# New cyclic order of the calls on TensorE, ScalarE, VectorE and GpSimd in the attention units of a fused transformer kernel, and 20 start fillers for 14

**Profiler page.** The page is one execution under the profiler, slowest core; times in us unless marked ns, Lnnn a source line. Parts: engine busy times, 40 slices in busy tenths (PEclk is TensorE's granted clock), DMA queues, the critical chain, the costliest instruction groups (busy, mean ns, idle before and its releaser), DMA issues.

```text
span 470.2 us, 23415 instructions; the slowest of 8 cores (461.9 to 470.2 us)
## 1 busy us (share of the span) xinstructions
PE 423.5 (90%) x8870; PEld 322.5 (69%) x8870; DVE 394.8 (84%) x1418; ACT 376.5 (80%) x1476; POOL 287.7 (61%) x438
## 2 busy tenths in 40 slices
PE   7988999999999979889898988898988989898986
PEld 3775567687777757767676766777776767676654
DVE  5775898988899957899998999998999998999823
ACT  3573577979798947989989898989899998989755
POOL 1355887764677744487775768775878755665200
PEclk9787888888888857999999999999999999999999
DMA  7700222231121210222231212401222310000100
GB/s 184 227 3 1 57 60 68 59 115 40 52 66 58 79 68 20 59 59 59 59 123 42 59 58 61 135 29 43 60 59 75 116 31 26 26 27 24 28 2 19
DMA packets 22863, 28.61 MB, mean 61 GB/s; under 512 B 4192, under 2 KB 20960, under 8 KB 22752
## 3 DMA queue, kind: packets, MB, share of 16 engines
q1 hardware_dynamic: 22464, 26.77, 19.3%
q10 hardware_dynamic: 288, 0.33, 0.2%
HBM read 18.24 MB, written 0.20 MB: 39 GB/s over the span
## 4 chain that ended last, share of the span: by engine, by line
PE 60%; ACT 22%; issue 10%; DVE 7%; POOL 0%; ACTq 0%; DVEq 0%
PE PS L648 10%; PE PS L668 9%; PE PS L417 8%; ACT L912 8%; PE PS L554 6%; PE PS L567 6%; PE PS L597 4%; ACT heads L885 4%; PE PS L699 2%; PE PS L582 2%; PE PS L620 2%; ACT pe L860 2%; ACT sq L835 2%; ACT gate L908 2%; PE PS L584 1%
## 5 line engine op out<-in xcount | busy, mean ns | idle before, releaser
L1239 POOL TENSOR_TENSOR rsum<-rt 128x256 f32<-128x256 f32 (+1 forms) x144 | 100.4, 717 | 65.2 <-DVE rt L1075 42.7
L1227 POOL TENSOR_TENSOR sq_lo<-sq 128x256 bf16<-128x256 f32 (+1 forms) x144 | 91.0, 640 | 56.9 <-ACT sq L835 56.2
L860 ACT ACTIVATE pe<-sh,rn 128x64 f32<-128x64 f32 x288 | 96.7, 336 | 1.8
L885 ACT ACTIVATE heads<-PS 64x128 f32<-64x128 f32 (+1 forms) x288 | 75.3, 262 | 19.3 <-PE PS L648 15.3
L554 PE MATMUL PS<-xs,w_qkv 128*128 128x128 bf16 (+1 forms) x864 | 70.2, 222 | 0.0
L835 ACT ACTIVATE sq<-PS 128x256 f32<-128x256 f32 (+1 forms) x144 | 52.9, 368 | 21.0 <-PE PS L554 18.8
L417 PE MATMUL PS<-filler 128*128 128x512 bf16 x164 | 60.8, 424 | 7.4 <-ACT heads L885 5.9
L648 PEld LDWEIGHTS PS<-pT,v_before 32*128 32x128 bf16 x1584 | 43.9, 94 | 33.7 <-issue 24.6
L648 PE MATMUL PS<-pT,v_before 32*128 32x64 bf16 x1584 | 65.4, 192 | 0.7 <-ACT heads L885 0.6
L648 PE MATMUL PS<-pT,v_own 32*128 32x64 bf16 x1584 | 64.0, 191 | 0.0
L1064 DVE STREAM_SHUFFLE partner<-PS 128x256 f32<-128x256 f32 (+1 forms) x144 | 60.8, 422 | 0.0
(11 more groups left out here) (125 smaller groups left out, 940.6 us busy)
## 6 DMA issues: line engine op xcount, KB each, us to landing
w_qkv<-in_w_qkv SPq DMA_DIRECT2D x48, 192.0 KB, 2.9
v_before<-v_own SPq DMA_DIRECT2D x72, 96.0 KB, 2.0
wo<-in_wo SPq DMA_DIRECT2D x6, 512.0 KB, 4.7
w<-in_w SPq DMA_DIRECT2D x6, 384.0 KB, 4.8
v_before<-v_own SPq DMA_DIRECT2D x48, 32.0 KB, 1.9
w<-in_w SPq DMA_DIRECT2D x6, 192.0 KB, 5.7
rot<-in_rot SPq DMA_DIRECT2D x1, 768.0 KB, 6.4
wq_a_sb<-in_wq_a ACTq DMA_DIRECT2D x1, 256.0 KB, 3.6
```

The source lines that it names most:

```text
L860: last = act.activation(pe_[:, n % R3, cols], sh[:, n % R3, cols], ACT.Exp, scale=rn[:, n % R4, 2 * j + h:2 * j + h + 1], accum_out=total[ ...
L885: last = act.activation(dst[:, g:], src[:, g:], ACT.Copy)
L1227: pool.tensor_tensor(pairs_of(sq_lo[:, n % R3, c, :])[:, :, u:], pairs_of(words)[:, :, u:], pairs_of(part(words, HIGH))[:, :, u:], ALU.sub ...
L1239: pool.tensor_tensor(pairs_of(rsum[:, n % R4, c, :])[:, :, u:], turned_by(0), turned_by(1), ALU.add).then_inc(rotsum[c], 1)
```

**Old kernel.**

- time, median of 3 runs: 471.37 us (468.68 to 474.31)
- time of the profiled execution: 472.13 us
- its span on the slowest core (core 4): 470.2 us
- spans of all cores: 461.9 to 470.2 us
- granted TensorE clock, mean by core: 0.916 to 0.933
- busy: PE, DVE, ACT, POOL: 423.5, 394.8, 376.5, 287.7 us
- ACT_TABLE_LOAD at L912: x32, 41.1 us, 1283 ns each

**Task.**

```python
for i in range(DEPTH):                        # 6
    x = attn_layer(shift_tokens(x), Wqkv[i], q_scale[i], k_scale[i], Wo[i]) + x
    x = ffn_layer(shift_tokens(x), ln_g[i], ln_b[i], W1[i], b1[i], W2[i], b2[i]) + x

def attn_layer(x, Wqkv, qs, ksc, Wo):         # 16 heads of 64, windows of 32
    ...
    q = l2norm(q) * qs
    k = l2norm(k) * ksc
    ...                                       # rotary
    out = local_attention(q, k, v)            # a window sees itself and the one before
    return out.reshape(b, n, INNER) @ Wo

def ffn_layer(x, g, bln, W1, b1, W2, b2):
    ...                                       # layer norm to xn
    a, gate = jnp.split(xn @ W1 + b1, 2, -1)
    return a * jax.nn.gelu(gate, approximate=False) @ W2 + b2
```

**Patch.** The same calls are made on the four engines in another order in each step. On ScalarE, the call `table(GELU)` moves from the end of the step's list to its head, the gates follow the norms, and `table(LN_EXP)` stays at the end, behind the exponents, which move there. On TensorE, the second projection comes behind the second half of the mix, no longer beside the first projection; some calls change the step in which they are made (`sum_squares`, `project 1`, `out_project`, `ln_var`, `exponents`, `copy_values` and others). START_FILL, the number of filler matmuls ahead of the first real one, goes from 14 to 20.

```diff
@@ -27,7 +27,7 @@
 
 P = 128
 CORES = 8
-START_FILL = 14
+START_FILL = 20
 BATCH, SEQ, DIM = 4, 512, 128
 
 
@@ -715,30 +715,30 @@
                 pe.matmul(PS[:, Z_BANKS[s], Z_VAR], mean_w[:, :], lnt_a[:, 0, tokens(s)], start=True, stop=True).then_inc(z_var, 1)
 
             for step in STEPS:
-                norm_a(step + TICK_0)
+                fill(step)
+                unit(step, 1, sum_squares)
+                chunk(step, 2, out_project, 2)
                 unit(step, 2, project, 0)
-                chunk(step, 4, up, 1, f_xn, f_gates)
-                fill(step)
-                unit(step, -3, mix, 1)
-                at_last(step, 2, z_variance, 0)
                 chunk(step, 1, out_project, 0)
                 fill(step)
+                at_last(step, 1, z_centre, 0)
+                chunk(step, 4, up, 1, f_xn, f_gates)
+                unit(step, -3, mix, 1)
+                unit(step, 2, project, 1)
+                at_last(step, 2, z_variance, 0)
+                chunk(step, 1, out_project, 1)
+                chunk(step, 3, ln_var)
+                norm_a(step + TICK_0)
                 unit(step, 0, scores)
+                early(step, 4, up, 0, f_gate, f_up)
                 chunk(step, 2, out_project, 3)
+                unit(step, 1, spread_norms)
                 fill(step)
-                unit(step, 1, spread_norms)
                 unit(step, 1, values)
-                early(step, 4, up, 0, f_gate, f_up)
-                chunk(step, 1, out_project, 1)
+                fill(step)
+                unit(step, -2, mix, 0)
                 chunk(step, 2, ln_centre)
-                unit(step, -2, mix, 0)
-                unit(step, 2, sum_squares)
-                fill(step)
-                unit(step, 3, project, 1)
-                chunk(step, 2, ln_var)
-                chunk(step, 1, out_project, 2)
                 early(step, 4, down)
-                at_last(step, 1, z_centre, 0)
             keep_clock(B_NORM, 3)
             for m in (LAST - 1, LAST):
                 up(m, 0, f_gate, f_up)
@@ -933,24 +933,24 @@
                 act.activation(lnt_a[:, 2, tokens(s)], lnt_a[:, 1, tokens(s)], ACT.Exp, scale=-0.5).then_inc(z_rstd, 1)
 
             for step in STEPS:
+                early(step, 3, table, GELU)
+                at_last(step, 2, z_rstds, 0)
+                unit(step, -2, keep_heads, 0)
                 norm_a(step + TICK_0)
-                chunk(step, 3, ln_rstd)
-                chunk(step, 5, next_tokens)
-                unit(step, -3, keep_heads, 1)
-                at_last(step, 2, z_rstds, 0)
-                unit(step, -1, exponents)
+                next_rotary(step, 4)
                 chunk(step, 2, ln_square)
-                unit(step, 1, copy_values)
-                next_rotary(step, 4)
-                unit(step, -2, keep_heads, 0)
-                unit(step, 3, squared, 1)
-                chunk(step, 2, ln_log)
                 unit(step, 2, log_norms)
                 unit(step, 3, squared, 0)
                 unit(step, 2, norms)
+                early(step, 3, gates)
+                chunk(step, 4, next_tokens)
                 at_last(step, 1, z_square, 0)
-                early(step, 3, table, GELU)
-                early(step, 3, gates)
+                unit(step, -2, keep_heads, 1)
+                chunk(step, 2, ln_log)
+                unit(step, 3, squared, 1)
+                chunk(step, 2, ln_rstd)
+                unit(step, 0, exponents)
+                unit(step, 2, copy_values)
                 early(step, 3, table, LN_EXP)
             act.preload_act_table_set(GELU)
             for m in (LAST - 1, LAST):
@@ -1179,29 +1179,29 @@
                 dve.tensor_tensor(z_out[:, tokens(s)], PS[:, Z_BANKS[s], Z_CENTRE], lnt_a[:, 2, tokens(s)], ALU.mult).then_inc(z_y, 1)
 
             for step in STEPS:
-                norm_a(step + TICK_0)
+                at_last(step, 3, z_scale, 0)
+                unit(step, 2, swap, 0)
+                unit(step, 1, lower_norms)
+                unit(step, 2, cosines, 0)
+                unit(step, -2, turn)
+                chunk(step, 2, residual)
+                unit(step, 2, sines, 0)
+                chunk(step, 3, ln_scale)
                 unit(step, 0, find_peaks)
                 early(step, 4, hidden)
+                unit(step, 1, normalise_keys)
+                chunk(step, 3, ln_shift)
+                unit(step, 2, swap, 1)
+                unit(step, 2, cosines, 1)
+                early(step, 4, next_x)
+                at_last(step, 0, z_add, 0)
                 unit(step, 2, floor_squares)
-                chunk(step, 3, ln_scale)
                 unit(step, -1, invert_sums)
-                chunk(step, 3, ln_shift)
+                unit(step, 2, sines, 1)
+                unit(step, -1, divide)
                 unit(step, 0, shift)
-                unit(step, -1, divide)
-                early(step, 4, next_x)
-                unit(step, 3, swap, 1)
+                norm_a(step + TICK_0)
                 unit(step, -1, lower_probs)
-                unit(step, 3, cosines, 0)
-                unit(step, 2, lower_norms)
-                unit(step, 3, swap, 0)
-                unit(step, -1, turn)
-                unit(step, 3, cosines, 1)
-                chunk(step, 1, residual)
-                unit(step, 2, normalise_keys)
-                unit(step, 3, sines, 1)
-                unit(step, 3, sines, 0)
-                at_last(step, 0, z_add, 0)
-                at_last(step, 3, z_scale, 0)
             for m in (LAST - 1, LAST):
                 hidden(m)
             for s in (1, 2):
@@ -1274,14 +1274,14 @@
             for hp in range(BLOCKS_A // 2, PAIRS):
                 lower_weights(hp)
             for step in STEPS:
+                unit(step, 3, lower_squares, 1)
+                unit(step, 3, add, 0)
                 first_norm(step + TICK_0, 6, lower_x)
-                unit(step, 3, lower_squares, 1)
                 chunk(step, 4, next_tokens)
-                unit(step, 3, lower_squares, 0)
+                unit(step, 2, lower_values)
                 next_weights(step, 1)
-                unit(step, 1, lower_values)
                 unit(step, 3, add, 1)
-                unit(step, 3, add, 0)
+                unit(step, 4, lower_squares, 0)
 
 
 # ---- launch: layouts in, eight cores, layout out ----
```

**After the run.** The change makes the kernel slower: 580.64 us (median of 4 runs, 574.19 to 588.63) against 470.02 us, a ratio of 1.229 with an interval of 1.218 to 1.239, so about 107 us of 470.

A forecast was written before the change was run, and what follows sets the result against it. No engine has much room in the unit loop (VectorE busy 58 of 62 us, ScalarE 56, TensorE 55.5). Base 471 us, plus 52 for table loads, plus 2 for start fillers, minus 5 for order: 520 us, range 468 to 548 us.

The forecast's parts named there:

- The number of table loads: ScalarE's list in the 16 early chunks: 5 or 6 table loads in each, where there were 2.
- Four more loads are 5.1 us of ScalarE per chunk: ScalarE, early chunks: further loads at 1.28 us each add 3.9 to 5.1 us of ScalarE per chunk.
- What of it shows: Early chunks, between norms and keys: most of the added load time shows, 3 to 3.5 us by 16, about 52 us.
- ScalarE's idle time of 2 us per chunk: Unit loop: ScalarE idles some 2 us in a four-unit chunk of about 21 us, set against the added loads.
- The place of the loads: ScalarE's loads ahead of and behind the gates: each priced at the same 1.28 us.
- The new order wins 5 us: Unit loop and perhaps the GELU step: reordering can win at most the waits, 5 us over the whole.
- Six more start fillers cost 1.3 to 2 us: Directly before the first real matmul: 14 fillers took 4.74 us, so six more cost 1.3 to 2 us.
- The other side: ScalarE's loads: compiler drops useless requests, ScalarE does no more than before, waits shorten, 464 us; faster by over 1%: 0.14.

The follow-up runs named there:

- the mended kernel: The changed kernel with GELU asked for directly ahead of the gates and LN_EXP directly behind them: 481.27 us, ratio 1.034 to the kernel before.

**Why the prediction was wrong in size and right in kind.**

**The number of table loads: right.** The prediction said that the compiler would put in further loads for the Ln, the Exp, the Gelu and the exponents, to 5 or 6 per early chunk where there were 2. There are six: 96 loads in the loop in place of 32. They are the main cause of the loss. With the two asked-for loads put back directly around the gates, and all else as changed, the kernel took 481.3 us, a ratio of 1.034 to the kernel before, while the changed kernel stands at 1.229: the 64 extra loads are worth 92 us of the 107. The reverse holds too: the kernel before with only its request for GELU moved to the head of the step went from 467.4 to 600.6 us (one run).

The rule behind it is in the Trainium skill, page "ScalarE: Activation LUTs", section "Table sets: the hidden batching unit": activations are to be batched by set, and Ln followed by Exp needs one load because a common set holds both. The trace agrees in the kernel before, where Ln and Exp follow each other with no load between them, and shows the trap in the changed one: there Exp got a load of its own behind the one put in for Ln, 1.93 us after it.

**Four more loads are 5.1 us of ScalarE per chunk: right. What of it shows: missed.** The prediction let ScalarE's idle time of 2 us per chunk take up part of them, and put 3 to 3.5 us per chunk, 52 us in all, on the clock on the wall. Measured were 92 us by 16 chunks, 5.8 us per chunk, more than the loads themselves. This term makes up the larger part of the miss: 520 us were forecast, the ratio of 1.229 is about 577 us, and 40 us of that lie here, the rest in the new order with its fillers (-3 us forecast, 16 us measured). Two things were wrong in this term.

- TensorE's clock was left out. TensorE stood still for the gates 16 times, 62.7 us in all, and behind a wait of 4.20 us it took 1.65 us for six matmuls that took 0.90 us ahead of it. The granted clock from 262 to 324 us fell from 1.00 to 0.81. With 14 filler matmuls in each wait the clock was 0.95 there and the time 24 us less (1.229 to 1.177), so the clock is worth at least that much of the 40 us that the term is short.
- The idle time took up less than was assumed. 52 us for 82 us of loads means 30 us taken up. With one extra load per chunk, behind the gates, 14 of its 20.5 us showed (495.6 for 481.3 us), with a clock of 1.00 from 262 to 324 us in both kernels: some 6 us, 0.4 us per chunk, were taken up. For all four loads it is at least 15 us, since the kernel with the fillers is 67 us above the one without extra loads and may still hold some cost of the clock. So at most some 16 of the 40 us stand here. Why the idle time took up so little was not tried; that it lies in short waits over four steps while the loads fall into one, with the other engines busy for about 90% of the time, is a reading.

**The place of the loads.** The prediction counted each load alike. One extra load per chunk behind the gates cost 14 us in 16 loads, 0.9 us each; the three ahead of the gates 77 us in 48, 1.6 us each. With TensorE's waits filled, 24 of the 77 us went, which leaves 1.1 us each. That fits a load ahead of the result that TensorE waits for costing slower matmuls as well as its own time. But the first extra load may also be cheaper because it is the first and finds idle time free; no run has three loads elsewhere. And in the kernel before with GELU asked for early, TensorE waited only 4.7 us for the gates, and the clock fell to 0.67 all the same, with many more short waits for the heads and the norms.

**The new order wins 5 us: wrong in sign.** With the loads mended the new order, with 20 fillers, is 3.4% slower than the old one, 16 us. The prediction argued that reordering could only win waits, and had no term for new ones. With the loads mended TensorE waits 14.7 us in 15 waits for the gates on core 4, 7.4 us in 19 for VectorE's shifted scores and 3.5 us in 15 for VectorE's keys, none of which the kernel before has; gone are 6.1 us in 16 waits for VectorE's normalised input. But moving TensorE's up projection back behind the values didn't bring the time down (1.030 against 1.034): the wait for the gates came back in front of the mix, which waits for ScalarE's copy of the heads (on core 0 19.4 us, against 14.7 us for the gates and 8.5 us for the heads). VectorE is 10 us busier in it on core 4, 404.9 for 394.8 us, in instructions of unchanged shape (the sines take 462 ns for 412, the division by the sums 552 for 487). The granted clock is not the reason, since cores of both kernels with a mean clock of 0.989 to 0.993 lie 13 to 18 us apart. What of the 16 us is ScalarE's lateness, what VectorE's, and what its longer instructions, is open.

**Six more start fillers cost 1.3 to 2 us: near at the start, open at the end.** The first real matmul starts at 8.14 us on core 4 where it started at 5.92, 2.2 us later. The last chunk's first residual stream is made at 60.5 us where it was 60.2, so nearly all was given back by then, with a granted clock from 20 to 50 us of 0.94 on this core where it was 0.78. With 14 fillers again the mended kernel stood at 1.021 and not 1.034, with intervals that barely part and taken at two times; that the fillers cost more than their 2.2 us is suggested and not shown.

**The other side.** The prediction's strongest way to a faster kernel, that the compiler would drop the useless requests, didn't happen: a request for GELU that serves nothing is still carried out at 1.28 us.

**What to carry to other kernels.**

Treat a table load as part of the calls that it serves: when calls of ScalarE are reordered, check every function between two loads against the set that is then in place, and count ACT_TABLE_LOAD by line in the profile, since those at a line of an activation and not at that of the request are the compiler's. Price a delay on one engine at what the engine behind it pays: here a load of 1.28 us ahead of TensorE's wait cost 1.6 us on average, and 1.1 us when fillers kept TensorE's clock up. The idle share of an engine is no budget for a block of work that comes in one step: of 2 us of idle time per chunk one extra load used 0.4 us.

**What the runs showed of the hardware.**

- A table load took 1283 ns in every one of its instances, at every line, and the next activation began 10 ns after its end (401.52 + 1.28, then 402.81 us). The Trainium skill, page "ScalarE: Activation LUTs", section "What ACT_TABLE_LOAD costs", gives the same 1283 ns and adds a drain of about 1380 ns, to 2.66 us for a switch. The load agrees; no such drain shows on either side of the loads here (the activation ahead of this one ended at 401.50 us), and 64 loads cost 92 us with all that followed from them, where 2.66 us each would be 170 us. The measurement decides.
- 224 useless matmuls made the kernel 24 us faster. TensorE was waiting anyway, and its clock from 262 to 324 us was 0.95 where it had been 0.81.
- Two of VectorE's elementwise instructions on SBUF operands took 50 to 65 ns longer with no change of shape in the new order with mended loads (462 for 412 ns, 552 for 487 ns). In the changed kernel itself the same two took 433 and 471 ns, so the new order alone doesn't fix their length. What they ran into was not tried.
